# Attention stage of a graph network: order of VectorE's and ScalarE's work in a quad's own set, and the clears of the own-row buffers

## The chip, the cores and the metric

The kernel runs on 1 core of one Trainium2 chip. The metric is device time in microseconds (us) of the whole program, from one launch. TensorE (PE in the profile), VectorE (DVE), ScalarE (ACT), GpSimd (POOL) and SyncE (SP) run side by side and meet at semaphores.

## What is computed

```python
h = jnp.maximum(_layernorm(x, axis=-1), 0.0)
# attention over links, 8 heads of 32, x is 50000 x 256:
q, k, v = (h @ W.T + b for the three of q, k, v)
scores = einsum('ehd,ehd->eh', q[src], k[dst]) / sqrt(32)
probs = softmax of scores over the links with the same dst
x = x + segment_sum(v[src] * probs, dst) @ Wo.T + bo
h = jnp.maximum(_layernorm(x, axis=-1), 0.0)
# then three message-passing layers, each: (mean of h[src]) @ Wl + h @ Wr, batch norm, relu, + h
x = x + layers(h)
```

`src` and `dst` hold 75,000 links: 25,000 drawn and one loop from each node to itself. Most nodes have only the loop.

## The kernel before

The program sorts the nodes by their number of links (`place_nodes`), splits the weights into an upper and a lower fp32r part (`prepare`), runs the attention for nodes that have a link besides their loop (`attend`), treats the nodes with only a loop (`settle`, `pass_on`) and last runs the layers of the linked nodes (`link_layers`). Only `attend` is touched.

**Quads and sets.** `attend` walks 40 quads of 512 nodes, 4 rows on each of 128 partitions. A quad has one own set (r = 0, the nodes' own rows) and R linked sets (r = 1 to R, the rows of the r-th link's source). R is 7 for quad 0, 3 for quad 1, 2 for quads 2 to 9 and 1 for quads 10 to 39. In a step for set `g`, `ahead` is the next set and `far` the one after it; `before` is the previous quad.

**One set, in order.** GpSimd gathers its rows: own rows into `xo` (4 buffers, `own`, L855), linked rows into `xl` (5 buffers, L883). VectorE takes mean and variance (`statistics`, L1123, L1127), ScalarE the root (`deviation`, L1004), VectorE the reciprocal and shift (`shift`, L1132, L1134), ScalarE the normalized rows `h` (`normalize`, L1012). TensorE turns `h` in two halves (`up`, L913, into `ps_t`). For each half ScalarE keeps the upper part (`keep_hi`, L1021) and VectorE the rest (`keep_lo`, L1139). TensorE multiplies (`products`, L920 to L948). For an own set ScalarE copies the result of each of 4 tiles (`keep_own`, L1033, L1034); for a linked set VectorE subtracts the own one (`differ`, L1155).

**One quad's end**, spread over the next sets. `scores` (L1162 to L1167), `below` (L1177 on), `exponent` (ScalarE, L1040), `weigh` (L1194 to L1213, writes `o`), `turn_o` (TensorE, L957, into `ps_t` again), `keep_o` and `keep_o_lo` (L1046, L1143), `project_out` (L964 on), `residual` (L1223, frees the `xo` buffer for the quad four later and writes `x1`), `statistics2`, `deviation2`, `shift2`, `normalize2` (L1231, L1050, L1241, L1057), then SyncE stores.

**What sets the order.** Each engine's program is written out by hand, in order, and no engine overtakes its own queue. The `step` functions of the engines hold that order. `turn_o` of half j waits until `keep_lo` of the same half of the quad's first linked set has read `ps_t[j]`:

```python
def turn_o(quad, j, after):
    pe.wait_ge(o_done, quad.q + 1)
    pe.wait_ge(lo_ready, 2 * after + j + 1)
```

TensorE's order over an own set and the linked set r = 1 is: products 0 and 1, up(ahead, 0), products 2 and 3, up(ahead, 1); then products 0 and 1, turn_o(before, 0), turn_o(before, 1), products 2 and 3, up(ahead, 0), up(ahead, 1), project_out(before).

Of the kernel before, what the change touches and what calls it, by code (L numbers as in the profile page):

```python
# [750 lines left out]
def attend(nc, pl, con, sgn, x, src, w, x1_rows, h_rows):  # L751
# [10 lines left out]
    MAXR, LX = pl.max_deg, 5  # L762
    src_rows = src.rearrange("(e o) -> e o", o=1)
    with ExitStack() as ctx:
# [7 lines left out]
        def sem(n):  # L772
            return lend(nc, sgn, taken)

        def own_sem(n):
            return nc.alloc_semaphore("att_" + n)
# [15 lines left out]
        sd2, rstd2, nmr2 = sb("sd2", [P, 2, QT]), sb("rstd2", [P, 2, QT]), sb("nmr2", [P, 2, QT])  # L792
        ps_t, ps_qv, ps_k, ps_p = ([ps(f"{n}{j}") for j in range(2)] for n in ("ps_t", "ps_qv", "ps_k", "ps_p"))
        own_in, ids_in = ([own_sem(f"{n}{j}") for j in range(4)] for n in ("own_in", "ids_in"))
        link_in, xo_clear, xl_clear = [own_sem(f"link_in{j}") for j in range(LX)], sem("xo_clear"), sem("xl_clear")
        stats, var, std, rs, norm, h_ready = sem("stats"), sem("var"), sem("std"), sem("rs"), sem("norm"), sem("h_ready")
        t_up, hi_ready, lo_ready, prod_up = sem("t_up"), sem("hi_ready"), sem("lo_ready"), sem("prod_up")
        own_kept, link_kept = sem("own_kept"), sem("link_kept")
# [44 lines left out]
        @where(block.gpsimd, con, True)  # L843
        def _(pool):
            G = nc.gpsimd
            e_bound, n_bound = pool.to_reg(pl.E - 1), pool.to_reg(pl.N - 1)

            def own(quad):
                if quad.q < 4:
                    pool.wait_ge(xo_clear, quad.q + 1)  # L850
                else:
                    pool.wait_ge(x1_ready, quad.q - 3)
                for t in range(QT):
                    at = quad.at * QT + t
                    G.indirect_dma_start(  # L855
                        out=xo[quad.q4][:, t, :], out_offset=None, in_=x[:, :],
                        in_offset=bass.IndirectOffsetOnAxis(ap=con["node"][:, at:at + 1], axis=0),
                        bounds_check=n_bound, oob_is_err=False).then_inc(own_in[quad.q4], 16)

            def links_on(g, k):  # L860

                way = 1 if k > 0 else -1
                while g is not None and k:
                    g = g + way
                    k -= way if g is not None and g.r else 0
                return g

            def sources(g):
                for at in range(g.at, g.at + QT):
                    G.indirect_dma_start(  # L870
                        out=con["src_at"][:, at:at + 1], out_offset=None, in_=src_rows,
                        in_offset=bass.IndirectOffsetOnAxis(ap=con["edge_at"][:, at:at + 1], axis=0),
                        bounds_check=e_bound, oob_is_err=False).then_inc(ids_in[g.l % 4], 16)

            def linked(g):
                pool.wait_ge(ids_in[g.l % 4], 64 * (g.l // 4) + 64)
                back = links_on(g, -LX)
                if back is None:
                    pool.wait_ge(xl_clear, g.l + 1)
                else:  # L880
                    pool.wait_ge(h_ready, back.s + 1)
                for t in range(QT):
                    G.indirect_dma_start(  # L883
                        out=xl[g.l % LX][:, t, :], out_offset=None, in_=x[:, :],
                        in_offset=bass.IndirectOffsetOnAxis(ap=con["src_at"][:, g.at + t:g.at + t + 1], axis=0),
                        bounds_check=n_bound, oob_is_err=False).then_inc(link_in[g.l % LX], 16)
            start = quads[0].sets()[1]
            sources(start)
            sources(links_on(start, 1))

            def step(quad):
                own(quad)
                for g in quad.sets()[1:]:
                    if links_on(g, 2) is not None:
                        sources(links_on(g, 2))
                    linked(g)
            for quad in quads:
                step(quad)
# [101 lines left out]
        def _(act):  # L1000
# [35 lines left out]
            def exponent(quad):  # L1036
                act.wait_ge(dif_ready, quad.q + 1)
                if later(quad.q):
                    act.wait_ge(o_done, quad.q)
                nc.scalar.activation(ex[:, 0:quad.R + 1, :], dif[:, 0:quad.R + 1, :], ACT.Exp, scale=SCALE).then_inc(ex_ready, 1)  # L1040
# [20 lines left out]
            def step(quad):  # L1061
                before = quad + -1
                for g in quad.sets():
                    ahead, far = g + 1, g + 2
                    if g.r == 0:
                        keep_own(g, 0)
                        keep_own(g, 1)
                        if before is not None:
                            exponent(before)
                    elif g.r == 1 and before is not None:  # L1070
                        keep_o(before, 0)
                        keep_o(before, 1)
                    if finishing(g) is not None:
                        normalize2(finishing(g))
                    if ahead is not None:
                        keep_hi(ahead, 0)
                    if g.r == 0:
                        keep_own(g, 2)
                        keep_own(g, 3)
                    if far is not None:  # L1080
                        deviation(far)
                    if closing(g) is not None:
                        deviation2(closing(g))
                    if ahead is not None:
                        keep_hi(ahead, 1)
                    if far is not None:
                        normalize(far, 0)
                        normalize(far, 1)
# [18 lines left out]
        @where(block.vector, con, True)  # L1107
        def _(dve):
            V = nc.vector
            V.memset(xo[0][:], 0.0).then_inc(xo_clear, 1)  # L1110
            for j in range(LX):
                V.memset(xl[j][:], 0.0).then_inc(xl_clear, 1)
                if 0 < j < 4:
                    V.memset(xo[j][:], 0.0).then_inc(xo_clear, 1)
            heads = lambda v: v.rearrange("p t (h d) -> p (t h) d", h=H)

            def statistics(g):
# [19 lines left out]
            def keep_lo(g, j):  # L1137
                dve.wait_ge(hi_ready, 2 * g.s + j + 1)
                V.tensor_tensor(hT_lo[j][:], ps_t[j][:, :], hT_hi[j][:].bitcast(F32), ALU.subtract).then_inc(lo_ready, 1)  # L1139
# [106 lines left out]
            def step(quad):  # L1246
                before = quad + -1
                for g in quad.sets():
# [7 lines left out]
                    if closing(g) is not None:  # L1256
                        residual(closing(g))
                    if g.r == 0:
                        if ahead is not None:
                            keep_lo(ahead, 0)  # L1260
                        if before is not None:
                            weigh(before)
                        if far is not None:
                            statistics(far)
                        if closing(g) is not None:
                            statistics2(closing(g))
                        if ahead is not None:
                            keep_lo(ahead, 1)
                    else:
                        differ(g, 0)  # L1270
                        differ(g, 1)
# [2016 lines left out]
```

## Time and profile before

| | |
|---|---|
| median of 3 runs | 4254.56 us (4245.89 to 4302.52) |
| the profiled execution | 4258.67 us, its span 4257.1 us |
| mean granted TensorE clock | 0.911 of full |
| busy | PE 3152.3 us (74%), DVE 2782.5 (65%), POOL 2349.0 (55%), ACT 1691.9 (40%) |
| `attend`, first own rows' statistics to the last stores | about 345 to 1627 us of the span |

The page gives busy time of each engine over the span; `attend` is read in the timeline, which lists the instructions of an engine with their start, duration and, in brackets, the idle time of the engine before them and what ended it. Clock 1.00 is full TensorE clock (2.4 GHz) and 0.5 its lower level (1.2 GHz); a number between is a mean over a stretch that had both.

### The profile page before, as it was taken

To read this page: it belongs to the slowest core of one execution; us is meant where nothing else is said; L and a number is where in the kernel's file an instruction comes from. 1 tells how busy PE (TensorE), PEld (TensorE's weight loads), DVE (VectorE), ACT (ScalarE), POOL (GpSimd) and SP (SyncE) were. 2 spreads that over 40 slices of the span, in tenths; PEclk is the share of its full clock that TensorE was granted. 3 is DMA by queue.
4 is the path that set the end of the run, shared out by engine and by line. 5 is a ranking of instruction groups with operands and counts; after the bars stand their busy time and mean duration, and the time that the engine had idled before them with its cause. 6 is when DMAs were issued, how large, how long until landed. Compare 5 with 4: busy or idle time off the path is not lost. (4 is left out here: it accounts for less than half of the span.)

```text
span 4257.1 us, 64169 instructions
## 1 busy us (share of the span) xinstructions
PE 3152.3 (74%) x21327; PEld 2902.2 (68%) x21327; DVE 2782.5 (65%) x6217; ACT 1691.9 (40%) x3450; POOL 2349.0 (55%) x2497
## 2 busy tenths in 40 slices
PE   0014688888888883777769999996798799747773
PEld 0004576677777772556569999996798799747763
DVE  8955877777777775666657777774565566445552
ACT  0002344456666663676722222222343344312321
POOL 0147754344444423555337777765773775477773
PEclk9997888999999996998989999998999899879886
DMA  0011222122222213555456666654765766455552
GB/s 10 4 20 26 60 62 63 60 66 84 90 80 81 84 58 109 206 198 201 180 181 213 206 210 209 208 198 140 199 224 175 187 222 204 157 140 183 175 172 77
DMA packets 212332, 577.00 MB, mean 136 GB/s; under 512 B 68106, under 2 KB 73279, under 8 KB 212075
## 3 DMA queue, kind: packets, MB, share of 16 engines
q1 hardware_dynamic: 114922, 356.67, 23.9%
q0 software_dynamic: 97152, 217.09, 18.2%
q8 instruction: 140, 2.29, 0.2%
q14 instruction: 118, 0.96, 0.1%
HBM read 319.35 MB, written 258.67 MB: 136 GB/s over the span
## 5 line engine op out<-in xcount | busy, mean ns | idle before, releaser
L2064 POOL DMA_INDIRECT link_rows<-h_rows,row_at x672 | 713.1, 1061 | 329.1 <-issue 217.9
L2152 ACT ACTIVATE link_mean<-link_sm,inv_deg 128x256 f32<-128x256 f32 x480 | 204.9, 498 | 713.2 <-DVE link_sm L2190 713.2
L1892 ACT CAST pass_hT_hi<-pass_h 128x512 fp32r<-128x512 f32 x348 | 204.7, 588 | 528.5 <-PE pass_h L1853 527.0
L855 POOL DMA_INDIRECT att_xo<-in_x,node x160 | 161.8, 1011 | 448.7 <-DVE att_x L1223 410.6
L1871 PE MATMUL pass_z<-w_hi_s,pass_hT_lo 128*128 128x256 f32 x1392 | 392.4, 282 | 0.0
L1869 PE MATMUL pass_z<-w_hi_s,pass_hT_hi 128*128 128x256 f32 x1392 | 392.2, 282 | 0.0
L1870 PE MATMUL pass_z<-w_lo_s,pass_hT_hi 128*128 128x256 f32 x1392 | 392.1, 282 | 0.0
L1909 DVE TENSOR_TENSOR pass_hT_lo<-pass_h,pass_hT_hi 128x512 fp32r<-128x512 f32 x348 | 240.1, 690 | 229.6 <-ACT pass_hT_hi L1892 229.4
L2195 DVE TENSOR_TENSOR link_hT_lo<-link_h,link_hT_hi 128x512 fp32r<-128x512 f32 x240 | 165.3, 689 | 312.5 <-ACT link_hT_hi L2161 312.5
L2107 PE MATMUL link_a<-ident,link_mean 128*128 128x128 f32 x960 | 159.4, 292 | 243.1 <-ACT link_mean L2152 243.1
L870 POOL DMA_INDIRECT src_at<-in_src,edge_at x224 | 241.2, 1077 | 108.1 <-issue 108.1
L1807 POOL DMA_INDIRECT pass_rid<-node_places,pass_sid x224 | 244.4, 1091 | 102.0 <-issue 55.8
L2107 PEld LDWEIGHTS link_a<-ident,link_mean 128*128 128x128 f32 x960 | 118.9, 150 | 253.6 <-ACT link_mean L2152 253.6
L1424 POOL DMA_INDIRECT lone_x<-in_x,lone_id x232 | 233.5, 1006 | 103.0 <-issue 55.7
L1792 POOL DMA_INDIRECT out_x<-pass_rows,pass_oid x232 | 231.8, 999 | 102.1 <-issue 52.8
L2117 PE MATMUL link_z<-w_hi_r,link_hT_lo 128*128 128x256 f32 x960 | 283.4, 295 | 0.0
L2116 PE MATMUL link_z<-w_lo_r,link_hT_hi 128*128 128x256 f32 x960 | 283.3, 295 | 0.0
L2115 PE MATMUL link_z<-w_hi_r,link_hT_hi 128*128 128x256 f32 x960 | 282.3, 294 | 0.0
L2115 PE MATMUL link_z<-w_hi_l,link_aT_hi 128*128 128x256 f32 x960 | 276.9, 288 | 0.0
L2116 PE MATMUL link_z<-w_lo_l,link_aT_hi 128*128 128x256 f32 x960 | 275.8, 287 | 0.0
L2117 PE MATMUL link_z<-w_hi_l,link_aT_lo 128*128 128x256 f32 x960 | 275.3, 287 | 0.0
L1870 PEld LDWEIGHTS pass_z<-w_lo_s,pass_hT_hi 128*128 128x128 f32 x1392 | 263.2, 189 | 14.5
(406 smaller groups left out, 10846.0 us busy)
## 6 DMA issues: line engine op xcount, KB each, us to landing
link_hs<-h_rows SPq DMA_DIRECT2D x120, 512.0 KB, 4.8
h_rows<-pass_rows SPq DMA_DIRECT2D x116, 512.0 KB, 5.0
h_rows<-link_res SPq DMA_DIRECT2D x80, 512.0 KB, 3.5
x_rows<-lone_x SPq DMA_DIRECT2D x58, 512.0 KB, 2.9
h_rows<-lone_ho SPq DMA_DIRECT2D x58, 512.0 KB, 4.3
pass_rows<-h_rows SPq DMA_DIRECT2D x58, 512.0 KB, 4.3
pass_xs<-x_rows SPq DMA_DIRECT2D x58, 512.0 KB
x_rows<-att_x SPq DMA_DIRECT2D x40, 512.0 KB, 2.7
```

The source lines that it names most:

```text
L870: G.indirect_dma_start(out=con["src_at"][:, at:at + 1], out_offset=None, in_=src_rows, in_offset=bass.IndirectOffsetOnAxis(ap=con["edge_at ...
L1424: G.indirect_dma_start(out=xs[b.b8][:, t, :], out_offset=None, in_=x[:, :], in_offset=bass.IndirectOffsetOnAxis(ap=ids[b.b8][:, t:t + 1], ...
L1807: G.indirect_dma_start(out=rid[u][:, t:t + 1], out_offset=None, in_=place_of[:, :], in_offset=bass.IndirectOffsetOnAxis(ap=sid[u][:, t:t + ...
L1869: nc.tensor.matmul(region, hT_hi[s.i2][j][:, mine], hi[:, c, :], start=False, stop=False)
L1870: nc.tensor.matmul(region, hT_hi[s.i2][j][:, mine], lo[:, c, :], start=False, stop=False)
L1871: ins = nc.tensor.matmul(region, hT_lo[s.i2][j][:, mine], hi[:, c, :], start=False, stop=(t == 1 and c == C - 1))
L1909: V.tensor_tensor(hT_lo[s.i2][j][:], ps_h[j][:, :], hT_hi[s.i2][j][:].bitcast(F32), ALU.subtract).then_inc(lo_ready, 1)
L2064: G.indirect_dma_start(out=rows[s % RS][:, t, :], out_offset=None, in_=h_rows[q.k][:, :], in_offset=bass.IndirectOffsetOnAxis(ap=con["row_ ...
L2107: ins = nc.tensor.transpose(ps_a[j][:, at:at + P], mean[q.n2][:, 2 * j + t, c * P:(c + 1) * P], con["ident"][:])
L2115: nc.tensor.matmul(region, v_hi[:, mine], hi[:, c, :], start=False, stop=False)
L2116: nc.tensor.matmul(region, v_hi[:, mine], lo[:, c, :], start=False, stop=False)
L2117: ins = nc.tensor.matmul(region, v_lo[:, mine], hi[:, c, :], start=False, stop=(end and c == C - 1))
```

## The change

Four edits, all in `attend`:

- The four clears of the `xo` buffers on VectorE, their semaphore and GpSimd's wait on it are gone.
- ScalarE, own set: `exponent(before)` runs ahead of `keep_own(g, 1)`.
- ScalarE, every set: `keep_hi(ahead, 1)` runs ahead of `deviation(far)` and `deviation2(closing)`.
- VectorE, own set: `statistics(far)` runs ahead of `keep_lo(ahead, 0)` and `weigh(before)`, and `keep_lo(ahead, 1)` ahead of `statistics2(closing)`.

```diff
@@ attend, GpSimd
             def own(quad):
-                if quad.q < 4:
-                    pool.wait_ge(xo_clear, quad.q + 1)
-                else:
+                if quad.q >= 4:
                     pool.wait_ge(x1_ready, quad.q - 3)
@@ attend, ScalarE's step
                     if g.r == 0:
                         keep_own(g, 0)
-                        keep_own(g, 1)
                         if before is not None:
                             exponent(before)
+                        keep_own(g, 1)
...
                     if g.r == 0:
                         keep_own(g, 2)
                         keep_own(g, 3)
+                    if ahead is not None:
+                        keep_hi(ahead, 1)
                     if far is not None:
                         deviation(far)
                     if closing(g) is not None:
                         deviation2(closing(g))
-                    if ahead is not None:
-                        keep_hi(ahead, 1)
@@ attend, VectorE
-            V.memset(xo[0][:], 0.0).then_inc(xo_clear, 1)
             for j in range(LX):
                 V.memset(xl[j][:], 0.0).then_inc(xl_clear, 1)
-                if 0 < j < 4:
-                    V.memset(xo[j][:], 0.0).then_inc(xo_clear, 1)
@@ attend, VectorE's step
                     if g.r == 0:
+                        if far is not None:
+                            statistics(far)
                         if ahead is not None:
                             keep_lo(ahead, 0)
                         if before is not None:
                             weigh(before)
-                        if far is not None:
-                            statistics(far)
+                        if ahead is not None:
+                            keep_lo(ahead, 1)
                         if closing(g) is not None:
                             statistics2(closing(g))
-                        if ahead is not None:
-                            keep_lo(ahead, 1)
```

## Rows read from the trace of the kernel before

**Rows 1.** The page, its first line: the span.

```profile
span 4257.1 us, 64169 instructions
```

**Rows 2.** Windows: stage, two quads, R = 2 quads, R = 1 quads; columns in first line.

```profile
core 0: us, PE busy (x) PEld busy (x) DVE busy (x) ACT busy (x) POOL busy (x), PEclk, DMA share, GB/s
345.50:1627.00 1281.50, 1058.40 (x5936) 912.38 (x5936) 959.76 (x2458) 695.63 (x1392) 618.48 (x595) 0.92 0.22 70
1110.62:1136.83 26.21, 23.21 (x135) 20.36 (x135) 19.48 (x53) 16.14 (x32) 12.57 (x13) 0.93 0.25 81
1136.83:1161.85 25.02, 21.95 (x135) 19.10 (x135) 19.43 (x53) 15.91 (x32) 12.06 (x13) 1.00 0.26 85
532.24:853.61 321.37, 262.67 (x1361) 223.07 (x1361) 246.99 (x609) 154.74 (x312) 148.23 (x145) 0.88 0.19 61
880.72:1571.50 690.78, 609.15 (x3619) 531.69 (x3619) 524.76 (x1405) 432.63 (x864) 314.78 (x307) 0.97 0.25 81
```

**Rows 3.** Waits from 880 to 1572 us: total us, times, longest.

```profile
PE att_ps_t L957 <- DVE att_hT_lo L1139: 84.6, 28, 3.1
```

**Rows 4.** Timeline of PE in one R = 1 quad: start, us, instruction, idle before.

```profile
1136.83 0.63 PE L957 MATMUL att_ps_t<-ident,att_o 128*128 128x128 f32 x4 [3.00 <-DVE att_hT_lo L1139]
...
1140.45 1.22 PE L913 MATMUL att_ps_t<-ident,att_h 128*128 128x128 f32 x8
```

**Rows 5.** Timeline of ACT in the same quad.

```profile
1124.79 0.58 ACT L1033 COPY att_own_qv<-att_ps_qv 128x512 f32<-128x512 f32 x1 [1.49 <-PE att_ps_k L940]
...
1125.67 1.28 ACT L1040 ACT_TABLE_LOAD   x1
...
1129.94 0.59 ACT L1033 COPY att_own_qv<-att_ps_qv 128x512 f32<-128x512 f32 x1 [1.49 <-PE att_ps_k L940]
...
1135.19 0.30 ACT L1050 ACTIVATE att_sd<-att_mv,eps 128x4 f32<-128x4 f32 x1 [1.41 <-DVE att_mv L1235]
1135.39 0.56 ACT L1021 CAST att_hT_hi<-att_ps_t 128x512 fp32r<-128x512 f32 x1
1137.03 2.08 ACT L1012 ACTIVATE att_h<-att_xo,att_nmr,att_rstd 128x256 f32<-128x256 f32 x4 [1.07 <-DVE att_nmr L1134]
```

**Rows 6.** Timeline of DVE in the same quad.

```profile
1122.94 1.28 DVE L1223 TENSOR_TENSOR att_x<-att_xo,att_ps_p 128x512 f32<-128x512 f32 x2
1127.73 0.69 DVE L1139 TENSOR_TENSOR att_hT_lo<-att_ps_t,att_hT_hi 128x512 fp32r<-128x512 f32 x1 [3.50 <-ACT att_hT_hi L1021]
...
1131.64 1.40 DVE L1123 BATCH_NORM_STATS2 att_st<-att_xo 128x6 f32<-128x256 f32 x4
...
1133.36 1.37 DVE L1231 BATCH_NORM_STATS2 att_st<-att_x 128x6 f32<-128x256 f32 x4
...
1135.99 0.69 DVE L1139 TENSOR_TENSOR att_hT_lo<-att_ps_t,att_hT_hi 128x512 fp32r<-128x512 f32 x1 [0.84 <-ACT att_hT_hi L1021]
...
1139.61 1.29 DVE L1143 TENSOR_TENSOR att_oT_lo<-att_ps_t,att_oT_hi 128x512 fp32r<-128x512 f32 x2 [1.03 <-ACT att_oT_hi L1046]
```

**Rows 7.** Timeline in one R = 2 quad, DVE first, then PE.

```profile
755.65 0.69 DVE L1139 TENSOR_TENSOR att_hT_lo<-att_ps_t,att_hT_hi 128x512 fp32r<-128x512 f32 x1 [0.84 <-ACT att_hT_hi L1021]
...
758.78 0.66 PE L913 MATMUL att_ps_t<-ident,att_h 128*128 128x128 f32 x4 [3.00 <-ACT att_h L1012]
...
770.90 0.66 PE L957 MATMUL att_ps_t<-ident,att_o 128*128 128x128 f32 x4 [1.32 <-DVE att_o L1213]
...
774.24 1.09 PE L957 MATMUL att_ps_t<-ident,att_o 128*128 128x128 f32 x4 [2.69 <-DVE att_hT_lo L1139]
```

**Rows 8.** Timeline of PE in quad 0 and at quad 1's `turn_o`.

```profile
389.29 0.66 PE L913 MATMUL att_ps_t<-ident,att_h 128*128 128x128 f32 x4 [2.95 <-ACT att_h L1012]
...
480.80 0.45 PE L957 MATMUL att_ps_t<-ident,att_o 128*128 128x128 f32 x1 [2.23 <-DVE att_hT_lo L1139]
```

**Rows 9.** Timeline of DVE: the first own statistics, after the clears.

```profile
345.50 1.41 DVE L1123 BATCH_NORM_STATS2 att_st<-att_xo 128x6 f32<-128x256 f32 x4 [8.55 <-DMA att_xo<-in_x,node]
```

**Rows 10.** The page: own-row gathers on POOL, and their time to landing (last number).

```profile
L855 POOL DMA_INDIRECT att_xo<-in_x,node x160 | 161.8, 1011 | 448.7 <-DVE att_x L1223 410.6
...
att_xo<-in_x,node POOLq DMA_INDIRECT x160, 2.8
```

More of the change, by code:

```diff
@@ L794, in attend @@
         own_in, ids_in = ([own_sem(f"{n}{j}") for j in range(4)] for n in ("own_in", "ids_in"))
-        link_in, xo_clear, xl_clear = [own_sem(f"link_in{j}") for j in range(LX)], sem("xo_clear"), sem("xl_clear")
+        link_in, xl_clear = [own_sem(f"link_in{j}") for j in range(LX)], sem("xl_clear")
         stats, var, std, rs, norm, h_ready = sem("stats"), sem("var"), sem("std"), sem("rs"), sem("norm"), sem("h_ready")
```

## The prediction

> **What bounds the kernel now.** I read the page first: the span is 4257.1 us [rows 1], and the change touches only the attention stage. The windows view puts that stage at 1281.5 us with TensorE busy 1058 of them, against 960 for VectorE, 696 for ScalarE and 618 for GpSimd [rows 2]. So TensorE is the engine to follow, and the question is what it waits for. Most of the stage is quads with R = 1. Between the first and the last stalled turn of `o` there, 690.78 us hold 27 periods, 25.6 us each [rows 2]. The waits view shows 28 waits of TensorE at `turn_o` for `keep_lo`, 84.6 us in all, 3.0 us each [rows 3]. The reader should see that this is one stall per quad, always the same, and that the timeline shows no other stall of TensorE in these quads. The period alternates between 26.21 us, at a granted clock of 0.93, and 25.02 us at 1.00, with busy times of 23.21 and 21.95 us [rows 2]. So TensorE's own work is 21.95 us at full clock (2.4 GHz), the stall is 3.0, and every second quad loses another 1.2 us to a stretch at 1.2 GHz, which comes soon after the stall.
>
> What ends the stall is read on the two other engines. TensorE stands at `turn_o(before, 1)` from 1133.83 to 1136.83 [rows 4]. It waits for `keep_lo(ahead, 1)`, which VectorE starts at 1135.99, after 0.84 us idle for ScalarE's `keep_hi(ahead, 1)` [rows 6]. ScalarE runs that copy at 1135.39, only because it stands behind `deviation2`, which waited 1.41 us for VectorE's `statistics2` [rows 5]. TensorE turns half 1 right behind the product that `keep_own(g, 3)` copies, so the copy could run as soon as ScalarE has ended `keep_own(g, 3)`, which starts at 1129.94 [rows 5]. Meanwhile VectorE has a hole of 3.50 us before `keep_lo(ahead, 0)` [rows 6].
>
> **The change in an R = 1 quad.** I lay the same quad out again with the durations of these rows, times as before.
>
> ScalarE. `keep_own(g, 1)` waited 1.49 us for TensorE [rows 5]. The table load and the exponent now go into that hole. They start about 1123.3 instead of 1125.67 and end at 1124.9, so `keep_own(g, 1)` slips 0.1 us and `keep_hi(ahead, 0)` comes at 1125.7 instead of 1127.1. Nothing is added: there are two table loads per quad before and after.
>
> VectorE. `residual` ends at 1124.22 and `statistics(far)`, 1.72 us (1131.64 to 1133.36), fills the hole to 1125.95 [rows 6]. `keep_lo(ahead, 0)` starts about 1126.3. It and `weigh` take 3.91 us (1127.73 to 1131.64), to 1130.2. `keep_hi(ahead, 1)` runs from 1130.82 to 1131.38, so `keep_lo(ahead, 1)` starts at 1131.41, not 1135.99, and is done at 1132.10. TensorE comes to `turn_o(before, 1)` at 1133.83, so the stall of 3.00 us is gone, with 1.7 us to spare.
>
> What is late next? `statistics2` now starts at 1132.0 and takes 1.7, the shift 0.4, so `normalize` of the next own set starts at 1134.14, not 1137.03. ScalarE then keeps the upper parts of `o`, and VectorE starts `keep_o_lo` 2.58 us after `normalize` started (1137.03 to 1139.61) [rows 5, 6], at 1136.72; its halves are done at 1137.41 and 1138.01. TensorE wants the first at 1133.83 + 3.62 (1136.83 to 1140.45) [rows 4] = 1137.45, and the second about 0.5 later. With about 0.12 from VectorE's end to TensorE's start this is a new stall of some 0.2 us. This loop runs over ScalarE's last `keep_own`, `keep_lo`, `statistics2`, `normalize`, `keep_o`, `keep_o_lo` and back over TensorE. Its length is 22.2 us, hardly above TensorE's 21.95, so TensorE and this loop bound together. VectorE, 19.4 us busy per quad [rows 2], fits, but with 2.8 us left of which its handovers need about 2.3. I take 22.2 us and a clock that stays at 2.4 GHz, since the stall that goes ahead of each 1.2 GHz stretch is gone. The gain is 25.58 - 22.2 = 3.4 us a quad, over 28 quads 95 us. Bounds: 2.6 us a quad, if handovers add 0.8, to 3.6, if nothing does: 73 to 101.
>
> The Trainium skill, in "ScalarE: Activation LUTs", section "What ACT_TABLE_LOAD costs", prices each switch of table at 1283 ns of load and 1380 ns of drain, 2.66 us. The trace shows the load, 1.28 us at 1125.67 [rows 5], and no drain behind it, as the exponent starts 1.29 us after the load. By the page's sum the second load would end 1.4 us later, push `normalize` back by 0.6 us and take 17 us from the gain.
>
> **R = 2 quads.** Eight periods take 321.37 us, 40.2 each, at a clock of 0.88 [rows 2]. TensorE stalls three times: 3.00 us for `h` at `up`, 1.32 for `o`, 2.69 for `keep_lo` [rows 7]. Here the chain does not run over TensorE alone. `keep_lo(ahead, 1)` at 755.65 stood 0.84 us behind ScalarE's roots, and `normalize` and all that follows hang on it. With `keep_hi` ahead of the roots that wait is gone: 0.9 us. `o` is done as late as before, relative to that: just ahead of 770.90 before, so at 769.9 now (`normalize2` stands ahead of `keep_hi(ahead, 0)` as before). `keep_lo(ahead, 1)` then follows `weigh` at once and is done by 770.5, where it was done just ahead of 774.24: `statistics(far)` (1.72) is no longer between, nor the root and the copy (0.84). So the `turn_o(before, 1)` at 774.24 comes at 770.6, a gain of 3.7 us a quad. The 1.2 GHz stretches may shrink with the stalls; I put 4.0 us, over 8 quads 32 us. Bounds: 2 (new handovers) to 6 (full clock throughout): 16 to 48.
>
> **Quads 0 and 1.** Six linked sets of quad 0 stall TensorE 2.95 us each, behind the same order of root and copy (the first is shown) [rows 8]. Each gives 0.9 us, together 5.5, up to where GpSimd's gathers come first. The turn at 480.80 loses its 2.23 us of stall, and the next quad and sets give about 3.6 more: together 11 us, bounds 5 to 15. The last quad has a `turn_o` stall of its own, worth 1 us.
>
> **The clears.** Four clears of 0.9 us go from VectorE, but it stood idle 8.55 us after the last one for the rows of the first gather [rows 9], and GpSimd came to that gather after eight index gathers, long after the first clear. Worth 0. Were that cover gone it would be 4 us, the four clears.
>
> **Gathers.** `statistics(far)` in an own set moves up 7 us, and VectorE would stand behind a gather that had not landed. In R = 1 quads the four own gathers take 4 x 1.3 us and land 2.8 later [rows 10], 8 us after the `residual` that frees the buffer, and the statistics of that quad come one period (22 us) later: 14 us of slack. GpSimd itself waits for such buffers 410.6 us in all [rows 10], so it is not late. Cost 0.
>
> **Sum.** 95 + 32 + 11 + 1 = 139 us. Against the profiled span 4257.1 that is 4118, with the 1.6 us around it 4120. That execution was 4 us above the median of the runs shown, less than the sum can tell. I predict 4120 us.
>
> **Rivals.**
> A, the gain is there but VectorE and ScalarE's loop takes part of it back. For: the loop has no slack, and VectorE would be busy 88% in a fixed order. Against: every handover in it is a measured one. With a period of 23.9 us the R = 1 quads give 47 us, R = 2 quads 16, the rest 8: 71 us, 4188 us. 10%.
> B, the 1.2 GHz stretch stays in every second quad, though its stall is gone. For: R = 2 quads keep two stalls of their own. Against: the quads with 1.00 show that 3.0 us of stall does not always bring it, so 0.2 us hardly will. It costs 0.6 us a quad: 28 x 0.6 = 17, 4137 us. 12%, within my range.
> C, the change does not do what it says: `keep_lo(ahead, 1)` still comes late, since `weigh` now waits longer for the exponent. For: `exponent` now stands ahead of `keep_own(g, 1)` and waits for `below`. Against: `below` ends at 1122.94, ahead of the table load. It would leave 4247 us, only the gain of quad 0 and the like. 4%.
> D, slower: `statistics(far)` at its new place waits for its gather, and `keep_lo(ahead, 0)`, `weigh` and so TensorE wait behind it. It decides once gathers land more than 14 us later than they do. To be slower by 2% (85 us) it must give TensorE back the 3.4 us and 2.1 more (85 over 40 quads) in each quad, so gathers would have to land some 20 us later. Against: GpSimd's 410.6 us of idle time. 4340 us. 3%.
> The skill's table rule, as a mechanism here: the root would wait 0.6 us more per quad, 4137 us. The rows show 1.28 us, so 2%.
>
> **How the numbers follow.** My own forecast (4095 to 4170 by the bounds: gains of 73 + 16 + 5 + 1 = 95 to 101 + 48 + 15 + 1 = 165) has 69%, B 12, table 2, A 10, C 4, D 3. The range 4090 to 4175 takes in the forecast, B and the table rule and leaves out A's centre, C and D. Two per cent, about what a measurement of this kernel can tell from no change, is 85 us: faster means under 4169.5. Forecast, B, table rule give that nearly always, A one time in five: 0.84. Within 2%: 0.13. Slower: 0.03.
>
> **What would show it.** In the changed profile: `turn_o` in R = 1 quads with no stall on `att_hT_lo`; a period of 22.2 us and PEclk 1.00 through them; VectorE's hole before `keep_lo(ahead, 0)` under 0.5 us; instead a small wait of TensorE at L913 for `att_oT_lo`. R = 2 quads at 36 us with stalls of 2.1 and 1.3 to 2.8 us left. First own statistics still at 345.5. I am wrong if the period is above 23, if the clock stays at 0.97, or if `att_st` waits for DMA in own sets.

## The result and the profile after

The changed kernel takes 4097.59 us (median of 4, 4093.55 to 4099.28), beside 4252.93 us for the kernel before: ratio 0.961 (95% interval 0.954 to 0.968). Measured once more beside later experiments it was 4096.76 us, ratio 0.962 (0.960 to 0.963). The forecast was 4120 us, range 4090 to 4175. The direction and the mechanism were right, the size was short. The measured median lies in the range, but the ratio taken on the 4254.56 us from which the prediction started is 4088 us, just under its lower end. That last step hangs on noise: one of the four times of the kernel before, 4302.52 us, lifts their mean, and with the ratio of the second measurement the same sum gives 4092 us.

By the profiled executions the span fell by 160.6 us, where the sum of the prediction had 139. `residual` (L1223 before, L1218 after) runs once per quad, so its starts cut the stage the same way in both traces. First the windows view of the kernel before between quads 1, 9 and 37, columns as in [rows 2]:

```profile
545.40:866.85 321.45, 262.75 (x1367) 223.29 (x1366) 247.26 (x612) 155.25 (x314) 140.00 (x136) 0.88 0.19 59
866.85:1583.81 716.96, 632.34 (x3753) 552.01 (x3752) 544.18 (x1457) 448.77 (x898) 324.36 (x316) 0.97 0.24 80
```

And of the changed kernel, between the same quads, and for one R = 1 period:

```profile
529.52:810.45 280.93, 250.47 (x1368) 211.34 (x1368) 244.24 (x612) 157.18 (x314) 148.28 (x143) 0.95 0.22 69
810.45:1425.59 615.14, 611.18 (x3753) 535.45 (x3752) 541.35 (x1458) 449.71 (x897) 318.28 (x316) 1.00 0.28 94
1088.44:1110.41 21.97, 21.84 (x134) 19.12 (x135) 19.34 (x53) 16.05 (x33) 12.08 (x13) 1.00 0.29 96
```

| stretch | before | after | gain | forecast |
|---|---|---|---|---|
| up to quad 1's `residual` | 545.4 | 529.5 | 15.9 | 11 |
| 8 quads, R = 2 | 321.45 (40.18 each) | 280.93 (35.12 each) | 40.5 | 32 |
| 28 quads, R = 1 | 716.96 (25.61 each) | 615.14 (21.97 each) | 101.8 | 95 |
| last quads and all the rest | 2673.3 | 2670.9 | 2.4 | 1 |

So nearly the whole gain is where it was looked for. Behind the last `residual` the two traces have 2640.2 and 2639.5 us, so nothing after the stage moved. The steps show in the timelines. TensorE in an R = 1 quad, answering [rows 4]:

```profile
1084.21 1.03 PE L955 MATMUL att_ps_t<-ident,att_o 128*128 128x128 f32 x8
1088.44 1.23 PE L911 MATMUL att_ps_t<-ident,att_h 128*128 128x128 f32 x8
```

The two turns of `o` are now one group of eight matmuls with no idle time, 4.23 us ahead of `up`. ScalarE, answering [rows 5]:

```profile
1102.90 0.59 ACT L1031 COPY att_own_qv<-att_ps_qv 128x512 f32<-128x512 f32 x1 [1.49 <-PE att_ps_k L938]
1103.38 0.38 ACT L1032 COPY att_kk<-att_ps_k 128x256 f32<-128x256 f32 x1
1103.64 0.61 ACT L1019 CAST att_hT_hi<-att_ps_t 128x512 fp32r<-128x512 f32 x1
1104.27 1.28 ACT L1002 ACT_TABLE_LOAD   x1
1105.56 0.30 ACT L1002 ACTIVATE att_sd<-att_mv,eps 128x4 f32<-128x4 f32 x1
1106.73 0.30 ACT L1048 ACTIVATE att_sd<-att_mv,eps 128x4 f32<-128x4 f32 x1 [0.87 <-DVE att_mv L1230]
1106.99 2.08 ACT L1010 ACTIVATE att_h<-att_xo,att_nmr,att_rstd 128x256 f32<-128x256 f32 x4
```

VectorE, answering [rows 6]:

```profile
1096.11 1.28 DVE L1218 TENSOR_TENSOR att_x<-att_xo,att_ps_p 128x512 f32<-128x512 f32 x2
1097.32 1.40 DVE L1118 BATCH_NORM_STATS2 att_st<-att_xo 128x6 f32<-128x256 f32 x4
...
1099.13 0.69 DVE L1134 TENSOR_TENSOR att_hT_lo<-att_ps_t,att_hT_hi 128x512 fp32r<-128x512 f32 x1
...
1104.28 0.69 DVE L1134 TENSOR_TENSOR att_hT_lo<-att_ps_t,att_hT_hi 128x512 fp32r<-128x512 f32 x1 [1.16 <-ACT att_hT_hi L1019]
1104.89 1.39 DVE L1226 BATCH_NORM_STATS2 att_st<-att_x 128x6 f32<-128x256 f32 x4
...
1109.58 1.29 DVE L1138 TENSOR_TENSOR att_oT_lo<-att_ps_t,att_oT_hi 128x512 fp32r<-128x512 f32 x2 [0.83 <-ACT att_oT_hi L1044]
```

The reader should see three things. The hole of 3.50 us ahead of the first `keep_lo` is filled by `statistics(far)`. The `keep_lo` that ended TensorE's stall now comes 1.38 us after `keep_own(g, 3)` starts (1102.90 to 1104.28), where it came 6.05 after. And 1.16 us of idle time is left ahead of it, which matters for the experiments e3 to e5. In R = 2 quads two of the three stalls of [rows 7] are left, at `up` and for `o`:

```profile
715.79 0.86 PE L911 MATMUL att_ps_t<-ident,att_h 128*128 128x128 f32 x4 [2.04 <-ACT att_h L1010]
727.90 1.32 PE L955 MATMUL att_ps_t<-ident,att_o 128*128 128x128 f32 x8 [1.53 <-DVE att_o L1208]
```

### The profile page after: what moved, and what is told of

Same layout as the page of the kernel before. It is cut to its first block and busy times, and to the rows that moved or that the text cites. A ratio compares the mean times of both kernels' runs of the same rounds, so it can differ in the third digit from the quotient of the medians.

```text
span 4096.5 us, 64161 instructions
## 1 busy us (share of the span) xinstructions
PE 3114.7 (76%) x21327; PEld 2870.4 (70%) x21327; DVE 2772.8 (68%) x6213; ACT 1695.2 (41%) x3450; POOL 2345.8 (57%) x2497
## 5 line engine op out<-in xcount | busy, mean ns | idle before, releaser
L853 POOL DMA_INDIRECT att_xo<-in_x,node x160 | 166.3, 1040 | 306.5 <-DVE att_x L1218 268.1
L868 POOL DMA_INDIRECT src_at<-in_src,edge_at x224 | 230.3, 1028 | 108.4 <-issue 108.1
```

## The experiments

Each was measured on one chip together with the kernel before. Periods are from the starts of `residual` as above: quads 1 to 9 for R = 2, quads 9 to 37 for R = 1. The time outside these stretches also differs by some us from trace to trace, so small differences are read from the periods and not from the medians.

| kernel | built on | R = 2 | R = 1 | median us | ratio to before (95%) |
|---|---|---|---|---|---|
| before | | 40.18 | 25.61 | | |
| changed | | 35.12 | 21.97 | 4097.6 | 0.961 (0.954 to 0.968) |
| e1_hi_only | before | 37.77 | 24.25 | 4191.7 | 0.981 (0.974 to 0.988) |
| e2_exp_only | before | 40.19 | 23.58 | 4195.8 | 0.983 (0.975 to 0.990) |
| e3_exp_back | changed | 35.13 | 22.27 | 4110.2 | 0.963 (0.956 to 0.970) |
| e4_stats_back | changed | 37.56 | 22.45 | 4137.7 | 0.969 (0.962 to 0.976) |
| e5_lo_back | changed | 35.12 | 21.47 | 4091.2 | 0.960 (0.958 to 0.961) |
| e6_clears_back | changed | 35.12 | 21.97 | 4103.5 | 0.962 (0.961 to 0.964) |
| e7_dve_1 | changed | 35.12 | 22.30 | 4113.4 | 0.965 (0.964 to 0.967) |
| e8_dve_9 | changed | 35.12 | 25.99 | 4224.0 | 0.991 (0.989 to 0.993) |
| e9_norm2_late | changed | 32.83 | 21.97 | 4085.3 | 0.958 (0.957 to 0.960) |
| e10_shift_first | changed | 35.84 | 21.99 | 4107.8 | 0.964 (0.962 to 0.966) |
| e11_both | changed | 33.36 | 21.98 | 4088.8 | 0.960 (0.958 to 0.961) |
| e12_all | changed | 33.33 | 21.47 | 4074.2 | 0.956 (0.955 to 0.958) |
| e13_exp_split | changed | 33.35 | 21.97 | 4085.1 | 0.959 (0.957 to 0.960) |
| e14_best | changed | 33.35 | 21.47 | 4071.8 | 0.956 (0.954 to 0.957) |
| e15_after_again | changed | 35.12 | 21.98 | 4096.8 | 0.962 (0.960 to 0.963) |
| e16_norm2_lo | changed | 32.82 | 21.47 | 4065.0 | 0.954 (0.947 to 0.961) |

**e1, one edit alone: ScalarE's upper half ahead of the roots.**

```diff
+                    if ahead is not None:
+                        keep_hi(ahead, 1)
                     if far is not None:
                         deviation(far)
                     if closing(g) is not None:
                         deviation2(closing(g))
-                    if ahead is not None:
-                        keep_hi(ahead, 1)
```

> The kernel before with one edit alone: ScalarE runs keep_hi(ahead, 1) ahead of the two roots. Theory (the stall is a chain of handovers, each edit takes out its own link): VectorE's keep_lo(ahead, 1) loses the 0.84 us it stood idle and stays behind statistics and statistics2, so the turn_o stall in R = 1 quads falls from 3.0 to 2.15 us: 28 x 0.85 = 24 us. R = 2 quads gain about 1.8 us each in two places, 14 us, quads 0 and 1 about 7: 4213 us. Rival (only VectorE's order matters): 4258 us, the stall stays at 3.0.

It took 4191.7 us. Between the profiled executions the gain is 67 us (4257.1 to 4189.9), where the theory had 45. TensorE's timeline in an R = 1 quad shows the stall itself as expected:

```profile
1047.14 0.63 PE L957 MATMUL att_ps_t<-ident,att_o 128*128 128x128 f32 x4 [2.04 <-DVE att_hT_lo L1139]
```

The stall fell from 3.0 to 2.04 us, but the period fell by 1.36. The rest is the clock, as the windows view shows for this kernel's R = 2 and R = 1 stretches:

```profile
537.29:839.43 302.14, 258.86 (x1366) 219.87 (x1366) 243.12 (x612) 156.04 (x313) 143.37 (x139) 0.91 0.21 65
839.43:1518.55 679.12, 621.93 (x3754) 542.49 (x3753) 536.15 (x1457) 450.60 (x897) 328.63 (x316) 0.98 0.26 85
```

0.91 and 0.98, up from 0.88 and 0.97. The rival, that only VectorE's order matters, is out.

**e2, one edit alone: the exponent ahead of `keep_own(g, 1)`.**

```diff
                         keep_own(g, 0)
-                        keep_own(g, 1)
                         if before is not None:
                             exponent(before)
+                        keep_own(g, 1)
```

> The kernel before with one edit alone: exponent(before) ahead of keep_own(g, 1) on ScalarE. Theory (chain of handovers): in R = 1 quads keep_hi(ahead, 0) comes 1.4 us earlier, and with it keep_lo(ahead, 0), weigh, both statistics and keep_lo(ahead, 1), so the stall falls from 3.0 to 1.6 us: 28 x 1.4 = 39 us, 4219 us. R = 2 quads do not gain, since keep_own(g, 1) has nothing to wait for there. Rival (it only fills a hole of an engine that is off the path): 4258 us.

4195.8 us. R = 2 quads kept 40.19 us, as expected. In R = 1 quads the stall fell to 1.64 us, and the clock is 1.00:

```profile
1045.45 0.41 PE L957 MATMUL att_ps_t<-ident,att_o 128*128 128x128 f32 x2 [1.64 <-DVE att_hT_lo L1139]
```

```profile
868.15:1528.46 660.31, 614.65 (x3756) 535.17 (x3755) 541.67 (x1458) 446.08 (x898) 316.26 (x316) 1.00 0.26 87
```

The period fell by 2.03 us: 1.4 of stall and 0.6 of clock. The profiled gain is 60 us (4257.1 to 4197.0), where the theory, without the clock, had 39. With stalls of 1.6 us the R = 1 quads run at 2.4 GHz throughout; with 3.0 they do not.

**e3, the exponent put back in the changed kernel** (the same three lines, the other way round).

> The changed kernel with the exponent put back behind keep_own(g, 1). Theory (one chain with slack: VectorE stands idle 1.2 us ahead of keep_lo(ahead, 1), which takes up most of 1.4): period of R = 1 quads 22.0 to 22.2 us, 0 to 6 us in all, 4098 to 4104 us. Rival (gains of the edits add up): it costs what it brings alone, 39 us, 4137 us.

4110.2 us, R = 1 period 22.27. The same edit that brings 2.03 us a quad alone is worth 0.30 here, so the gains do not add up; the rival is out. The theory's 0 to 0.2 was a little low. The wait is now at `up`, where TensorE waits for `keep_o_lo`:

```profile
1050.25 0.52 PE L911 MATMUL att_ps_t<-ident,att_h 128*128 128x128 f32 x3 [0.45 <-DVE att_oT_lo L1138]
```

**e4, `statistics(far)` put back behind `weigh`.**

```diff
                     if g.r == 0:
-                        if far is not None:
-                            statistics(far)
                         if ahead is not None:
                             keep_lo(ahead, 0)
                         if before is not None:
                             weigh(before)
+                        if far is not None:
+                            statistics(far)
                         if ahead is not None:
                             keep_lo(ahead, 1)
```

> The changed kernel with statistics(far) put back behind weigh in the own set, still ahead of keep_lo(ahead, 1). Theory: in R = 1 quads 1.2 of its 1.7 us fall into VectorE's idle time ahead of keep_lo(ahead, 1), the rest lengthens the loop over normalize and keep_o_lo: period about 22.4 us, 28 x 0.4 = 12 us. In R = 2 quads the whole 1.7 us comes back as a stall at turn_o: 8 x 1.7 = 14 us. Together 4124 us. Rival (the loop over VectorE and ScalarE has 0.5 us of slack beside TensorE): only the 14 us, 4112 us.

4137.7 us, more than the expected 4124. R = 1: 22.45, as expected. R = 2: 37.56, 2.44 us a quad instead of 1.7. Its new stall at `turn_o` is as long as the statistics:

```profile
674.21 1.08 PE L955 MATMUL att_ps_t<-ident,att_o 128*128 128x128 f32 x4 [1.74 <-DVE att_hT_lo L1134]
```

The other 0.7 us goes with a slower TensorE: the clock of the R = 2 stretch is 0.91 here and 0.95 in the changed kernel.

**e5, `keep_lo(ahead, 1)` put back behind `statistics2`.**

```diff
-                        if ahead is not None:
-                            keep_lo(ahead, 1)
                         if closing(g) is not None:
                             statistics2(closing(g))
+                        if ahead is not None:
+                            keep_lo(ahead, 1)
```

> The changed kernel with keep_lo(ahead, 1) put back behind statistics2 in the own set. Theory (once keep_hi is ahead of the roots and statistics(far) is moved up, the place of keep_lo decides nothing): statistics2 falls into VectorE's 1.2 us of idle time, keep_lo(ahead, 1) is done 1.1 us later than now, still ahead of the turn, and normalize starts about 1.1 us earlier: 4094 to 4098 us, period 21.9 us. R = 2 quads as now, since they have no statistics2 there. Rival (the moved-up lower half is what removes the stall): turn_o waits 1 us or more in each quad, 4126 us.

4091.2 us. This fourth part of the change takes time rather than gives it: without it the R = 1 period is 21.47, not 21.97 us. `statistics2` fills the 1.16 us in which VectorE stood idle, so `normalize` and `keep_o_lo` come earlier. The windows view of this kernel between quads 9 and 37:

```profile
814.21:1415.27 601.06, 601.06 (x3753) 537.21 (x3752) 539.09 (x1458) 447.53 (x897) 323.38 (x316) 1.00 0.30 96
```

TensorE is busy 601.06 us of 601.06. So 21.47 is TensorE's own period, and 21.97 was set by something else. These 28 quads give 14 us, but the whole span fell by only 6.7 (4096.5 to 4089.8): e5 has 3.7 us more ahead of quad 1's `residual` and 3.5 more behind the last one, where the edit does not reach.

**e6, the clears put back.** The diff is the one ahead of the prediction, the other way round, for the clears, their semaphore and GpSimd's wait alone.

> The changed kernel with the four clears of the own-row buffers and GpSimd's wait on them put back. Theory (VectorE waits 12.8 us for the first gather in the changed kernel, which covers 4.3 us of clears): 4098 us, first own statistics at the same 345 us. Rival (they are on the path): 4102 us, first statistics 4 us later.

4103.5 us, ratio 0.962 (0.961 to 0.964), against 0.962 (0.960 to 0.963) for the changed kernel measured again. Both periods are the same to 0.01 us. The first own statistics come at 344.74 us with the clears and at 344.97 without:

```profile
326.76 0.91 DVE L1110 MEMSET att_xo<- 128x1024 f32 x1 [2.46 <-PEq L93]
...
344.74 1.41 DVE L1123 BATCH_NORM_STATS2 att_st<-att_xo 128x6 f32<-128x256 f32 x4 [8.48 <-DMA att_xo<-in_x,node]
```

In the changed kernel the idle time of that line is 12.77 us, so VectorE's clears only fill a wait. The 7 us between the medians do not come from them: of the 9.7 us between the two profiled spans 7.2 lie behind the last `residual` of the stage. The other 2.4 lie ahead of quad 1's (531.95 us here), where kernels without the clears have between 529.5 and 533.3.

**e7, slack of the loop: one more `bn_stats`.**

```diff
                         if ahead is not None:
                             keep_lo(ahead, 1)
+                        if closing(g) is not None:
+                            for j in range(1):
+                                V.bn_stats(st3[:, j, :], xo[(quad.q + 1) % 4][:, 0, :])
                         if closing(g) is not None:
                             statistics2(closing(g))
```

> The changed kernel with one more bn_stats of 256 columns (0.36 us, its result unused) on VectorE behind keep_lo(ahead, 1) in every own set that has a statistics2. It measures the slack of the loop over VectorE and ScalarE. Theory of the prediction (loop and TensorE bound together, no slack): the period grows by 0.3 to 0.36 us, 28 x 0.33 = 9 us, 4107 us. Rival (TensorE alone bounds, the loop has 0.3 us or more of slack): 4098 us, period 21.97.

0.36 us of VectorE make the period 0.33 longer (22.30), and TensorE's wait at `up` for `keep_o_lo` shows in its timeline:

```profile
1048.75 0.52 PE L912 MATMUL att_ps_t<-ident,att_h 128*128 128x128 f32 x3 [0.46 <-DVE att_oT_lo L1139]
```

The loop over VectorE and ScalarE has no slack in the changed kernel; together with e5 this shows that it, not TensorE's own work, sets 21.97. The rival is out.

**e8, the stall brought back at another place: nine of them** (`range(9)`).

> The changed kernel with nine such bn_stats (3.2 us) at the same place. It brings a stall of TensorE of about 3 us back into each R = 1 quad, at another instruction (up, waiting for keep_o_lo) than before. Theory (a stall of this length brings the 1.2 GHz stretches back): period 25.6 us in the mean at a granted clock of 0.97, 28 x 3.65 = 102 us, 4200 us. Rival (the low stretches have nothing to do with the stall): clock 1.00, period 25.0, 28 x 3.0 = 85 us, 4183 us.

4224.0 us, more than either had. The waits view has 28 stalls at `up`, 86.0 us in all, 3.07 each. Windows of two quads in a row:

```profile
1009.17:1034.07 24.90, 21.82 (x134) 19.11 (x135) 22.28 (x62) 16.06 (x33) 12.08 (x12) 1.00 0.24 80
1034.07:1060.51 26.44, 23.38 (x135) 20.60 (x135) 22.28 (x62) 16.06 (x33) 12.33 (x12) 0.94 0.27 86
```

As before the change [rows 2], one quad runs at 1.00 and the next has a stretch at 1.2 GHz and is 1.5 us longer. In the kernel before, the 3.0 us of waiting were for `turn_o`; here they are at another instruction and for another reason, and the clock falls all the same. The rival, a clock that has nothing to do with the stall, is out: the mean period is 25.99, not 25.0. It is also above the 25.6 expected, since the alternation breaks in mid-stage, where five periods in a row take 27.3 to 27.4 us at clocks of 0.87 to 0.90, with stalls no longer than elsewhere.

**e9 to e12, two ways to take the R = 2 stalls.** e9: in own sets, `normalize2` behind `keep_hi(ahead, 0)`:

```diff
-                    if finishing(g) is not None:
+                    if g.r and finishing(g) is not None:
                         normalize2(finishing(g))
                     if ahead is not None:
                         keep_hi(ahead, 0)
+                    if g.r == 0 and finishing(g) is not None:
+                        normalize2(finishing(g))
```

> The changed kernel, and in the own sets of quads behind an R = 2 quad ScalarE runs normalize2 (2.0 us) behind keep_hi(ahead, 0) instead of ahead of it. Theory (in R = 2 quads turn_o waits for o, and o for keep_lo(ahead, 0) behind that copy): o is done 2.0 us earlier, the stall of 1.3 to 1.5 us at turn_o is gone, R = 2 period 35.1 to 33.6 us, 8 x 1.5 = 12 us, 4086 us. Rival (TensorE bound there by its low clock): 35.1 us, 4098 us.

4085.3 us, R = 2 period 32.83: 2.3 us a quad, more than the 1.5 of the stall, with the clock at 0.96. By the windows 1.4 of them are idle time of TensorE and 0.9 busy time. The rival is out.

e10: in sets r >= 2, `keep_lo(ahead, 1)` and `shift(far)` ahead of `statistics2`, and `deviation2` behind `normalize`:

```diff
@@ ScalarE
-                    if closing(g) is not None:
+                    if g.r < 2 and closing(g) is not None:
                         deviation2(closing(g))
                     if far is not None:
                         normalize(far, 0)
                         normalize(far, 1)
+                    if g.r >= 2 and closing(g) is not None:
+                        deviation2(closing(g))
@@ VectorE
                         if far is not None:
                             statistics(far)
-                        if closing(g) is not None:
-                            statistics2(closing(g))
...
                         if ahead is not None:
                             keep_lo(ahead, 1)
                     if far is not None:
                         shift(far)
+                    if g.r >= 2 and closing(g) is not None:
+                        statistics2(closing(g))
```

> The changed kernel, and in linked sets r >= 2 that have a statistics2 VectorE runs keep_lo(ahead, 1) and shift(far) ahead of statistics2, and ScalarE normalize ahead of the second root. Theory (the stall of 2.04 us at up waits for normalize, but scores and below, which feed the exponent and o, come as late as before behind statistics2): the stall at up falls to about 0.4 us, and turn_o waits that much longer: R = 2 period 35.0 to 35.1, 4097 us. Rival (each stall taken away counts): 33.5 us, 4085 us.

The stall at `up` fell from 2.04 to 0.35 us, and the kernel got slower, 0.7 us a quad. ScalarE, and below it TensorE, in that kernel:

```profile
649.32 1.28 ACT L1038 ACT_TABLE_LOAD   x1
652.62 0.28 ACT L1038 ACTIVATE att_ex<-att_dif 128x96 f32<-128x96 f32 x1 [2.02 <-DVE att_dif L1183]
652.81 0.57 ACT L1031 COPY att_own_qv<-att_ps_qv 128x512 f32<-128x512 f32 x1
...
653.70 0.50 PE L918 MATMUL att_ps_qv<-w_qvk_hi,att_hT_hi 128*128 128x512 f32 x1 [1.67 <-ACT att_kk L1032]
```

ScalarE stands 2.02 us at the exponent, and TensorE 1.67 us for the `keep_own(g, 1)` that now stands behind it. This is the condition of the prediction's rival C, an exponent that waits for `below`, with another consequence than it had. Whether it costs the 0.7 us is asked in e13.

e11, both edits together:

> The edits of the two kernels before it together. Theory: VectorE's chain now sets the R = 2 period: o is 2.0 us earlier and neither stall is above 1.2 us: 33.0 us, and less where the clock rises, 8 x 2.1 = 17 us, 4081 us. Rival (no more than the first edit alone): 33.6 us, 4086 us.

4088.8 us, R = 2 period 33.36. Above the first edit alone, so e10's edit costs 0.5 us a quad beside it too, though the clock is 1.00. Neither theory nor rival had this. VectorE's timeline has the reason, first in e9 and then in e11:

```profile
638.18 0.17 DVE L1238 RECIPROCAL att_rstd<-att_sd 128x4 f32<-128x4 f32 x1
...
641.24 0.18 DVE L1240 RECIPROCAL att_rstd<-att_sd 128x4 f32<-128x4 f32 x1 [0.60 <-ACT att_sd L1048]
641.45 0.16 DVE L1242 SCALAR_TENSOR_TENSOR att_nmr<-att_mv,att_rstd 128x4 f32<-128x4 f32 x1
641.53 1.22 DVE L1161 TENSOR_TENSOR att_dif_qv<-att_dif_qv,att_kk 128x1024 f32<-128x1024 f32 x1
```

In e9 `shift2` has nothing to wait for: `keep_lo` and `shift(far)` stand between `statistics2` and it and cover ScalarE's root. In e11 it follows `statistics2` at once and waits 0.60 us for that root, which itself starts 0.29 us after its input is ready (0.03 in e9), since `normalize` stands ahead of it. `scores`, `below`, the exponent and `weigh` stand behind `shift2`. VectorE is busy 244 us of the R = 2 stretch in both kernels, and from 560 to 790 us the waits views differ, but for one wait of 0.2 us in e9, only in seven waits of 0.60 us: one more wait of 0.60 us a quad, for a period that is 0.53 longer.

e12, e11 with the own set's `keep_lo(ahead, 1)` behind `statistics2` as well:

> The same, and in own sets keep_lo(ahead, 1) behind statistics2, which took the R = 1 period to 21.47 us by itself. Theory (the loop over statistics2, normalize and keep_o_lo bounds R = 1 quads, VectorE's order of the rest R = 2 quads; the two do not touch): R = 1 period 21.47, R = 2 period 33.0 us, 28 x 0.5 + 17 = 31 us, 4067 us. Rival (the gains are not additive): 4078 us or more.

4074.2 us. R = 1 came at 21.47 as expected, R = 2 at 33.33 instead of 33.0.

**e13 and e14.** Does e10's loss come from the exponent's place? Here the exponent goes behind `keep_own(g, 1)` where the quad before has R >= 2, and only there:

```diff
                         keep_own(g, 0)
+                        if before is not None and before.R > 1:
+                            keep_own(g, 1)
                         if before is not None:
                             exponent(before)
-                        keep_own(g, 1)
+                        if before is None or before.R == 1:
+                            keep_own(g, 1)
```

> e11 with the exponent behind keep_own(g, 1) again, in own sets that follow an R >= 2 quad only. Theory (ScalarE stands 2 us at the exponent for below, and TensorE 1.67 us behind it for keep_own(g, 1)): that wait of TensorE goes, the exponent is followed by keep_hi(ahead, 0) at once, so o comes 0.9 us earlier: R = 2 period 33.36 to about 32.5 us, 8 x 0.85 = 7 us, 4082 us. Rival (the wait only moves to turn_o, whose time VectorE's weigh sets): 33.3 us, 4088 us.

> The same with the own set's keep_lo(ahead, 1) behind statistics2 (e12 with the split order). Theory: R = 2 period 32.5, R = 1 period 21.47 us: 7 us under e12's 4074, 4067 us. Rival: 4074 us.

The rival held in both: R = 2 stays at 33.35 us. The wait of 1.67 us is gone from its place and comes back in two others, as TensorE's timeline of e13 shows (the second was 0.56 us in e11):

```profile
646.38 0.47 PE L918 MATMUL att_ps_qv<-w_qvk_hi,att_hT_hi 128*128 128x512 f32 x1 [1.42 <-ACT att_kk L1032]
...
650.98 0.33 PE L955 MATMUL att_ps_t<-ident,att_o 128*128 128x128 f32 x1 [1.31 <-DVE att_o L1215]
```

So moving TensorE's waits does not change the period; what fits it is VectorE's chain over `shift2`, `scores` and `weigh`. e13 took 4085.1 us and e14 4071.8.

e15, the changed kernel once more:

> The changed kernel unchanged, beside the two before it. Both theories: R = 1 period 21.97, R = 2 period 35.1 us, ratio to the kernel before 0.961 to 0.963, so that e6, with the clears, at 0.9623 does not stand out.

It gave what stands in the table.

e16, the edits of e9 and e5 alone:

> The changed kernel with normalize2 behind keep_hi(ahead, 0) behind R = 2 quads (e9) and keep_lo(ahead, 1) behind statistics2 in own sets (e5), and nothing else. Theory (e10's edits cost 0.5 us a quad, since shift2 and with it scores and the exponent then wait for a root that stands behind normalize): R = 2 period 32.8, R = 1 period 21.47 us, 4 us under e12 and e14, 4068 us. Rival (the two edits do not add): R = 2 period 33.3 us, 4072 us.

4065.0 us, the fastest kernel of this study, 0.954 (0.947 to 0.961) of the kernel before and 32 us under the changed one. R = 2 is 32.82 and R = 1 21.47, so the edits of e9 and e5 add.

## Where the prediction was right, and where it failed

The sum was 21.6 us short: 8.5 in the R = 2 quads, 6.8 in the R = 1 quads, 4.9 in quads 0 and 1, 1.4 in the rest. Two steps failed. The clock that comes back with a stall was put at 0.3 us a quad in R = 2 quads, where TensorE's busy time fell by 1.5. And TensorE's busy time of 21.95 us was taken for its own work, so that the new period was laid out at 22.2 us and could not come under 21.95 in the bounds; it measured 21.97, over own work of 21.47.

**The stall and its cause** (right). One wait of 3.0 us a quad at `turn_o`, for a `keep_lo` behind a copy behind two roots. It is gone, and e1 to e4 show each link at its forecast length: 0.9, 1.4, and about 0.5 and 1.7 us for the statistics in R = 1 and R = 2 quads.

**"TensorE and this loop bound together", 22.2 us** (half right). The loop is the bound, as e7 shows: it is 21.97 us long, its handovers a little shorter than laid out (`normalize` starts 4.09 us after `keep_own(g, 3)`, where 4.20 was laid out). But "TensorE's own work is 21.95 us" was wrong: it is 21.47 us (e5). Busy time in the kernel before was read as work. A matmul's record runs on past the start of the next one, so it can cover a short wait. From start to start `up` and what follows it show this, first in the kernel before and then in e5:

```profile
1140.45 1.22 PE L913 MATMUL att_ps_t<-ident,att_h 128*128 128x128 f32 x8
1141.43 0.48 PE L964 MATMUL att_ps_p<-w_bias,ones_r 128*128 128x512 f32 x1
...
1085.89 1.03 PE L911 MATMUL att_ps_t<-ident,att_h 128*128 128x128 f32 x8
1086.68 0.48 PE L962 MATMUL att_ps_p<-w_bias,ones_r 128*128 128x512 f32 x1
```

`up` takes 0.98 us before and 0.79 in e5, and the matmul ahead of it 0.22 and 0.12. So before the change TensorE already waited 0.29 us at `up` in this quad, and no row showed it. The two halves of `turn_o` take 4.05 us from start to start before (1158.18 to 1162.23) and 0.79 in e5 (1103.44 to 1104.23), 3.26 more, where the idle time shown is 3.06. These 0.29 and 0.20 us make up the difference of 21.95 and 21.47. "The timeline shows no other stall" held for the rows and not for the engine, and the new wait of 0.2 us at `up` was added to a number that already held a wait there. The mis-sized term was the 28 x 3.4 = 95 us; it measured 101.8.

**"Bounds: 2.6 to 3.6 us"** (wrong by a hair). The upper bound took 21.95 as a floor. The gain was 3.64. The bounds of the sum have a slip of their own: gains of 95 to 165 us taken from the profiled 4258.67 give 4094 to 4164 us, not 4095 to 4170. The profiled gain of 160.6 lies inside them.

**R = 2 quads, 4.0 us each, 32 us** (the term that failed most). It measured 5.06 each, 40.5 us. The windows split it: TensorE's idle time fell by 3.53 us a quad, a little under the 3.7 laid out, and its busy time by 1.53 (262.75 to 250.47 us over eight quads), while the granted clock of the stretch went from 0.88 to 0.95. "I put 4.0 us" granted this second part 0.3 us. So the stalls were sized well and the clock was not. e1 and e4 agree: the copy ahead of the roots brings 2.41 us and the statistics 2.44, where 1.8 and 1.7 to 1.9 of stall were laid out.

**Quads 0 and 1, 11 us**: 15.9, above the upper bound of 15. Here the clock is the smaller part: from the first own statistics to quad 1's `residual` TensorE's idle time fell by 13.2 us and its busy time by 2.1, and 0.5 lies ahead of it. e1 alone brings 8.1 us of it, and with e4's order 6.3 are lost. Which of the waits laid out was too small was not taken apart.

**The clock in R = 1 quads, 1.00**: right, and rival B is out. The Trainium skill, in "TensorE: Matmul & The Clock Gate", section "What's actually happening", says that the low clock is the default and activity releases it. That less waiting goes with more clock agrees with e1, e2 and e8: R = 1 clocks of 0.98, 1.00 and 0.95 with stalls of 2.04, 1.64 and 3.07 us. Which level is the default no run here shows.

**The clears and the gathers, 0**: right (e6). `statistics(far)` waited for no gather in the changed kernel's R = 1 and R = 2 quads; ahead of 420 us, in quad 0, VectorE has one more wait for linked rows than before (11.8 us in two, against 7.7 in one). GpSimd's idle time for freed buffers fell from 410.6 to 268.1 us:

```profile
L853 POOL DMA_INDIRECT att_xo<-in_x,node x160 | 166.3, 1040 | 306.5 <-DVE att_x L1218 268.1
```

**The table load**: the row decided. In the changed kernel the root starts 1.29 us after its load begins (1104.27 to 1105.56), with no drain behind it, and a load ahead of the root costs nothing, since it ends 1.17 us before `deviation2` can run.

**Rival C** (4%) did not happen, but its condition can arise: in e10 the table load ends ahead of `below`, and the exponent holds `keep_own(g, 1)` back by 2 us.

**Not seen**: that one of the four edits works against the rest. With the copy ahead of the roots, the lower half ahead of `statistics2` leaves a hole that `statistics2` would have filled. The same layout as in the prediction shows it: VectorE was free at 1130.2, `keep_lo` could start at 1131.4, and nobody wanted it before 1133.8.

## What to carry to other kernels

When one stall goes, look for the loop that bounds next and ask which of the moved instructions lie on it: a result wanted late should not stand ahead of one wanted early, even if it was the one that ended the old stall. Price a stall of TensorE together with the clock that it takes down, and take TensorE's floor from issue intervals or from a stretch without waits, not from its busy time. Taking away the largest wait of TensorE can still lose time, if the new order makes another engine late at the chain that sets the period (e10).

## What the runs showed of the hardware that was not expected

In R = 1 quads the clock followed the length of the stall at either of two instructions. Stalls of 3.0 us each period gave stretches at 1.2 GHz in every second R = 1 quad (26.21 and 25.02 us [rows 2]; 26.44 and 24.90 us in most of e8), stalls of 2.04 us in some quads (0.98), one stall of 1.64 us or less a quad in none. R = 2 quads with two stalls each had 0.95 in the changed kernel, with 2.0 us at `up` and 1.6 in the mean for `o`, and 1.00 in e13, with 1.4 and 1.3 us. So in R = 1 quads two edits that took 0.96 and 1.4 us off the stall took 1.36 and 2.03 us off the period.
